# The map's write split in two, and the weighing's products in one piece: a windowed attention block with a depthwise convolution on eight cores

## The chip, the cores and the metric

The kernel runs on all 8 cores of one Trainium2 chip. Each core takes two of the 16 images; the cores share no data. The metric is the device time in microseconds of the slowest core, from its first instruction to its last with what lies around it; each time is a median over runs.

## What is computed

```python
def layer0(x):                       # 16 x 112 x 112 x 96
    xn = layer_norm(x, ln1_g, ln1_b)
    xs = roll(xn, (-3, -3))          # shifted windows of 7 x 7 tokens
    qkv = windows(xs) @ qkv_w + qkv_b
    attn = softmax(q * scale @ k.T + bias + mask)     # 3 heads of 32
    out = (attn @ v) @ proj_w + proj_b                # the weighing, the projection
    x = x + roll(unwindow(out), (3, 3))
    y = gelu(layer_norm(x, ln2_g, ln2_b) @ fc1_w + fc1_b)
    return x + y @ fc2_w + fc2_b
def layer1(x):
    y = relu(x)
    y = depthwise_conv_3x3(y) + dw_bias
    y = y @ pw_kernel + pw_bias      # 96 to 96 channels
    return batch_norm(y)
```

## The kernel before

**Tiles and stages.** A core walks over 32 strips (NS), 16 to an image. A strip is one row of 16 windows, 7 x 112 = 784 tokens. Every engine has a program of its own with a `step(t, phase)` for t from -4 on; the engines meet only at semaphores, and the order inside a step is written out by hand. In step t the strips are staged one behind another: the first norm, q, k and v run ahead of the attention of strip t; the hidden layer and second layer (GELU network) work on strip t - 1; the convolution on strip t - 3; its 1x1 product and the store on strip t - 4. `nth(strip, tiles, tile)` is the count that a semaphore has when a tile of a strip is done, of `tiles` per strip.

**TensorE's step** (L655 on): `queries_keys` (L418 queries, L422 keys, of strip t + 1), `values` (L438), `turn_x1` (L459: transposes of the second norm, two lots), `turn_x` (L592), `pointwise` (L634), then the hidden layer in six parts (`hidden`, L478 to L480, each three products; 448 columns in parts 0 to 2, 336 in parts 3 to 5), with the transposes of the probabilities (`turn_probs`, L530) between parts 2 and 3 and the weighing in two halves (`begin_weighing`, `end_weighing`; both record through `weigh_one`, L540) behind parts 3 and 4. Then come the second layer's first half (L502, L486), the projection (L652), half the scores of the next strip (L376), the second layer's second half and the rest of the scores. Part i of the hidden layer uses one of three banks in turn, and from part 3 on waits for the GELU of part i - 3 (`h_ready`).

**Weighing.** probT holds three groups g, each with the products of two heads: rows 0 to 48 (odd = 0) carry the even half of the windows' pairs and rows 64 to 112 (odd = 1) the odd half. `HEAD_OF[g][odd]` is the head, and the head sets the 32 columns of the array (and the partitions of the output); odd sets the rows and the bank, 5 or 0. A product has 49 rows, 32 columns and streams 49 columns; a strip has 48 of them (24 in each half), and the trace shows each as two records, as most f32 products here. The first half reads groups 0 and 1 and waits for ScalarE's second copy of probT (`pt_ready`); the second reads group 2 too and waits for the third copy. Before, six products in turn are

```python
                    weigh_one(phase, 0, q, side, 0)
                    weigh_one(phase, 0, q, side, 1)
                    weigh_one(phase, 1, q, side, 0)
                    weigh_one(phase, 0, q + 2, side, 0)
                    weigh_one(phase, 0, q + 2, side, 1)
                    weigh_one(phase, 1, q, side, 1)
```

that is heads 1, 0, 2, 1, 0, 2 on rows low, high, low, low, high, high.

**ScalarE's step** starts with `into_map` (L849, L850, L852): the second layer's result of strip t - 1 goes with a bias and ReLU from banks 3 and 4 (`y_tiles`: columns of a window 0 to 3 in bank 3, 4 to 6 in bank 4) into `ymap`, the map that the convolution reads, shifted back by three columns. Three activations write it: 15 windows, then the last window's two pieces. TensorE's queries go to banks 3 and 5 and its keys to bank 4, so both wait for `ymap_ready`. Then come `second_norm` (L772, x1n, waits for GpSimd's offset), `queries` (L735), `keys` (L744), exponentials (L725), copies, GELUs (L794) with the copies of probT (L803) between them, `attention_out` (L817, attnT), `first_norm` (L772, xn) and the load of the exponential's table (L864). In the order around the weighing ScalarE copies groups 0 and 1, applies the GELUs of parts 1 and 2, and copies group 2.

**VectorE** adds the bias to the scores (L1019), takes maxima and sums (L1029, L1037), subtracts for x1T_low (L1084, which TensorE's hidden layer waits for), multiplies the nine taps of the convolution (L1070, L1072), adds x to the projection (L1171) and gathers the norms' statistics (L1091 to L1114). **GpSimd** takes the inverse roots (L1305, rstd), the offset (L1308), the norms' rest (L1316), and subtracts and divides in the softmax (L1284, L1294). **SyncE** loads strips, stores rows, moves keys and copies the map's last two rows into the area below (`move_rows`, L307), behind `ymap_ready`.

Of the kernel before, what the change touches and what calls it, by code (L numbers as in the profile page):

```python
# [95 lines left out]
def swin_conv_kernel(nc, x, by_channel, by_lane, eyes, rel_bias, out):  # L96
# [43 lines left out]
    with ExitStack() as ctx:  # L140
# [122 lines left out]
        def _(sp):  # L263
# [35 lines left out]
            def move_rows(t):  # L299

                s = t - 2
                if not has(s):
                    return
                sp.wait_ge(ymap_ready, nth(s, 1, 0))
# [35 lines left out]
        def _(pe):  # L340
# [69 lines left out]
            def queries_keys(t):  # L410


                if not has(t + 1):
                    return
                pe.wait_ge(xt_ready, nth(t + 1, 2, 1))
                wait(pe, ymap_ready, nth(t - 2, 1, 0))
                for u in range(2):
                    pe.matmul(bank[QB[u]][:, 0:HALF], wqk[:, u, :], xT[:, u * HALF:(u + 1) * HALF],  # L418
                              start=True, stop=True).then_inc(q_psum, 1)
                wait(pe, ymap_ready, nth(t - 2, 1, 0))  # L420
                for u in range(2):
# [20 lines left out]
            def turn_x1(t):  # L442
# [5 lines left out]
                for i, (js, b) in enumerate(((range(4, 7), 2), (range(0, 4), 4))):  # L448
                    if i == 0:
                        pe.wait_ge(s_biased, nth(t, 3, 2))  # L450
                        if not has(t):
                            pe.wait_ge(h_ready, nth(t - 2, 6, 5))
                    else:
                        pe.wait_ge(x1n_ready, nth(t - 1, 1, 0))
                        pe.wait_ge(k_copied, nth(t + 1, 1, 0))
                        if not has(t + 1):
                            pe.wait_ge(ymap_ready, nth(t - 2, 1, 0))
                    for a, j in enumerate(js):
# [84 lines left out]

            tiles = [(q, side) for q in range(2) for side in range(2)]

            def begin_weighing(t, phase):

# [7 lines left out]
                if not has(t - 4):  # L555
                    pe.wait_ge(q_ready, nth(t + 1, 2, 1))
                pe.wait_ge(pt_ready, nth(t, 3, 1))
                for q, side in tiles:
                    weigh_one(phase, 0, q, side, 0)
                    weigh_one(phase, 0, q, side, 1)  # L560
                    weigh_one(phase, 1, q, side, 0)
                    weigh_one(phase, 0, q + 2, side, 0)
                    weigh_one(phase, 0, q + 2, side, 1)
                    weigh_one(phase, 1, q, side, 1)

            def end_weighing(t, phase):

                if not has(t):
                    return
                pe.wait_ge(pt_ready, nth(t, 3, 2))  # L570
                for q, side in tiles:
                    weigh_one(phase, 2, q, side, 0)
                    weigh_one(phase, 2, q, side, 1)
                    weigh_one(phase, 1, q + 2, side, 0)
                    weigh_one(phase, 2, q + 2, side, 0)
                    weigh_one(phase, 2, q + 2, side, 1)
                    mm = weigh_one(phase, 1, q + 2, side, 1)
                mm.then_inc(o_psum, 1)
# [24 lines left out]
            def pointwise(t, phase, i):  # L603
# [15 lines left out]
                if not has(t + 1):  # L619
                    pe.wait_ge(ymap_ready, nth(t - 2, 1, 0))  # L620
                    pe.wait_ge(out_ready, nth(t - 5, 2, 1 if above else i))
                if i == 0 and last:
                    pe.wait_ge(last_tap, 9)
                elif i == 0:
                    if above:

                        pe.wait_ge(wtap_ready, 1)
                        pe.wait_ge(ymap_ready, nth(NS - 1, 1, 0))
                        for row in range(SUMMED_ABOVE, WS):
                            through(strip, row, to(row))  # L630
# [4 lines left out]
                if i == 0 and last:  # L635
                    pe.wait_ge(wtap_ready, 1)
                    pe.wait_ge(ymap_ready, nth(NS - 1, 1, 0))
                    pe.wait_ge(rows_below[strip % 3], 16 * (strip // 3 + 1))
# [17 lines left out]
            def step(t, phase):  # L656
# [28 lines left out]
                turn_probs(t, 2)  # L685
                hidden(t, range(MC, MC + 1))
                begin_weighing(t, phase)
                hidden(t, range(MC + 1, MC + 2))
                end_weighing(t, phase)
                hidden(t, range(MC + 2, 2 * MC))  # L690
# [15 lines left out]
        def _(act):  # L706
# [123 lines left out]

            def into_map(t):

# [3 lines left out]
                s = t - 1  # L836
                wait(act, tap_done, nth(t - 4, 9, 8))
# [5 lines left out]
                act.wait_ge(y_psum, nth(s, 2, 1))  # L843
                src = y_tiles.rearrange("p j (w r) -> p r w j", w=NWIN)
                first_wrapped = WS - SHIFT
                for r0, nr, row in parts:
                    rows = slice(r0, r0 + nr)
                    body = ymap[:, row:row + nr, 1 + SHIFT:1 + SHIFT + TAIL * WS].rearrange("p r (w j) -> p r w j", j=WS)
# [29 lines left out]
            def step(t, phase):  # L878
                if t == NS - 1:

                    second_norm(t)
                    into_map(t)
                else:
                    into_map(t)
                    second_norm(t)
# [29 lines left out]
                first_norm(t + 1, (phase + 1) % UNROLL)  # L915
                load_exp(t + 1)

            steps(act, step, before={-2: first_use, 0: first_map})

        @block.vector  # L920
        def _(dve):
# [125 lines left out]
            def tap(t, phase, i, begin=0, end=WS):  # L1047
# [10 lines left out]
                if i == 0:  # L1058
                    dve.wait_ge(ymap_ready, nth(c + 1, 1, 0))
                    dve.wait_ge(rows_below[c % 3], 16 * (c // 3 + 1))  # L1060
# [56 lines left out]
            def last_tap_of(i):  # L1117

                if i == 0:
                    dve.wait_ge(ymap_ready, nth(NS - NWIN, 1, 0))  # L1120
                else:
# [327 lines left out]
```

## Time and profile before

| | |
|---|---|
| median of 3 runs | 788.43 us (786.89 to 788.66) |
| the profiled execution's own time | 788.86 us |
| its span (core 6, the slowest) | 787.3 us; the cores 781.7 to 787.3 |
| TensorE products | 700.5 us busy, 89% |
| VectorE | 680.8 us, 86% |
| ScalarE | 574.0 us, 73% |
| GpSimd | 455.6 us, 58% |
| mean granted TensorE clock, core 6 | 0.973 |
| chain that ended last | TensorE 45%, VectorE 30%, "issue" 18% |

Times in the rows are microseconds from the start of the span. A row of the timeline gives start, length, engine, line, instruction and tiles, with the number of instructions merged into it; where the engine was idle ahead of it, the idle time and what ended it stand in square brackets. The ends of products are modelled and overlap the next starts, so TensorE's rate is read from starts. PEld rows are weight loads. "Issue" in the chain is time in which the engine waited for nothing that the profile shows.

### The profile page before, as it was taken

What the parts mean: (1) busy time and instruction counts of PE and PEld (TensorE: products, weight loads), DVE (VectorE), ACT (ScalarE), POOL (GpSimd) and SP (SyncE); (2) the same over time, 40 slices, a digit from 0 to 9 for tenths busy, and PEclk for the clock granted to TensorE, in tenths of its full rate; (3) what the DMA queues carried; (4) which work ended last, traced back from release to release, by engine and by line L of the source; (5) the groups of instructions that cost most, each with busy time, mean ns of one, the idle gap of its engine ahead of it and who ended that gap; (6) DMA issues with size and microseconds to landing.
All of it is one profiled execution on the core that took longest, in us unless ns stands there. A gap on an engine that the chain in (4) does not pass through costs nothing.

```text
span 787.3 us, 30025 instructions; the slowest of 8 cores (781.7 to 787.3 us)
## 1 busy us (share of the span) xinstructions
PE 700.5 (89%) x10424; PEld 532.3 (68%) x10424; DVE 680.8 (86%) x1681; ACT 574.0 (73%) x1284; POOL 455.6 (58%) x652
## 2 busy tenths in 40 slices
PE   2779999999999999999989999999999999999787
PEld 2467667776666776766667766666776766677657
DVE  6666489999999999999989899999999999988974
ACT  1556878887777887877778877777887877767551
POOL 3854555666666566566656656666666676633420
PEclk9969999999999999999999999999999999999696
DMA  3000001111111101111111111111101111000001
GB/s 91 28 22 27 22 23 36 34 42 43 28 42 39 37 27 43 42 42 29 37 39 29 40 43 41 28 42 38 38 27 43 43 41 30 22 25 26 22 21 50
DMA packets 18222, 28.08 MB, mean 36 GB/s; under 512 B 5180, under 2 KB 11004, under 8 KB 18076
## 3 DMA queue, kind: packets, MB, share of 16 engines
q1 hardware_dynamic: 17788, 25.47, 11.4%
q8 instruction: 87, 1.43, 0.7%
q10 hardware_dynamic: 288, 0.70, 0.3%
q14 instruction: 59, 0.48, 0.2%
HBM read 10.52 MB, written 9.63 MB: 26 GB/s over the span
## 4 chain that ended last, share of the span: by engine, by line
PE 45%; DVE 30%; issue 18%; ACT 3%; POOL 1%; DVEq 1%; DMA 1%; SPq 0%; ACTq 0%; POOLq 0%
DVE acc L1072 10%; PE psum L486 8%; PE psum L540 7%; PE psum L478 7%; PE psum L530 5%; DVE stats L1091 4%; PE psum L479 4%; PE psum L480 4%; DVE prob L1019 4%; PE psum L652 4%; DVE smax L1029 2%; DVE x1T_low L1084 2%; DVE x L1171 2%; DVE ssum L1037 2%; PE psum L502 2%
## 5 line engine op out<-in xcount | busy, mean ns | idle before, releaser
L1072 DVE SCALAR_TENSOR_TENSOR acc<-ymap,channel_pack,acc 96x784 f32<-96x784 f32 (+4 forms) x347 | 319.2, 923 | 13.4 <-issue 0.3
L1305 POOL TENSOR_TENSOR rstd<-squares,minus_half 112x7 f32<-112x7 f32 x64 | 135.5, 2117 | 82.1 <-DVE squares L1114 82.1
L486 PE MATMUL psum<-hT,lane_pack 128*96 128x336 f32 (+1 forms) x384 | 142.0, 492 | 0.2 <-issue 0.2
L1294 POOL TENSOR_TENSOR prob<-prob,srec 128x392 f32<-128x392 f32 x96 | 81.7, 852 | 51.5 <-DVE srec L1045 47.6
L794 ACT ACTIVATE hT<-psum,bfc 128x448 f32<-128x448 f32 (+1 forms) x192 | 104.6, 578 | 2.5 <-PE psum L480 2.3
L478 PE MATMUL psum<-x1T_high,w_high 128*128 128x448 f32 (+1 forms) x192 | 78.0, 406 | 21.4 <-DVE x1T_low L1084 21.1
L1300 POOL TENSOR_TENSOR sum<-stats 112x7 f32<-112x7 f32 x64 | 19.1, 299 | 131.5 <-DVE stats L1091 131.4
L772 ACT ACTIVATE x1n<-x,offset,rstd 112x96 f32<-112x96 f32 x128 | 49.3, 456 | 48.1 <-POOL offset L1308 48.0
L849 ACT ACTIVATE ymap<-psum,channel_pack 96x735 f32<-96x735 f32 (+2 forms) x34 | 28.5, 838 | 74.9 <-PE psum L486 74.9
L1284 POOL TENSOR_TENSOR prob<-prob,smax 128x392 f32<-128x392 f32 x96 | 79.3, 856 | 0.2
L486 PEld LDWEIGHTS psum<-hT,lane_pack 128*96 128x96 f32 x384 | 56.0, 163 | 30.4 <-issue 15.0
L772 ACT ACTIVATE xn<-x_in,offset,rstd 112x96 f32<-112x96 f32 x128 | 49.3, 456 | 30.9 <-POOL offset L1308 30.9
L418 PE MATMUL psum<-xT,wqk 128*128 128x392 f32 x128 | 51.2, 523 | 22.8 <-ACT ymap L852 21.7
L1171 DVE TENSOR_TENSOR x<-psum,x_in 112x384 f32<-112x384 f32 x64 | 32.4, 508 | 41.0 <-PE psum L652 40.0
L479 PE MATMUL psum<-x1T_low,w_high 128*128 128x448 f32 (+1 forms) x192 | 66.3, 346 | 0.0
L480 PE MATMUL psum<-x1T_high,w_low 128*128 128x448 f32 (+1 forms) x192 | 66.3, 345 | 0.0
L376 PEld LDWEIGHTS psum<-k,qk 32*49 32x49 f32 x3072 | 41.1, 120 | 36.6 <-issue 36.6
L540 PEld LDWEIGHTS psum<-probT,vw 49*32 49x32 f32 x3072 | 50.5, 108 | 16.4 <-issue 16.4
L540 PE MATMUL psum<-probT,vw 49*32 49x49 f32 x3072 | 58.2, 212 | 2.4 <-ACT probT L803 0.9
L1037 DVE TENSOR_REDUCE ssum<-prob 128x8 f32<-128x392 f32 x96 | 52.4, 546 | 8.2 <-ACT prob L725 8.2
L652 PEld LDWEIGHTS psum<-channel_pack,attnT 128*112 128x112 f32 x448 | 50.2, 182 | 13.8 <-issue 13.7
L478 PEld LDWEIGHTS psum<-x1T_high,w_high 128*128 128x128 f32 x192 | 36.6, 191 | 31.9 <-issue 26.3
(115 smaller groups left out, 1578.3 us busy)
## 6 DMA issues: line engine op xcount, KB each, us to landing
out<-o_tile SPq DMA_DIRECT2D x32, 294.0 KB, 2.6
x_in<-x SPq DMA_DIRECT2D x32, 275.6 KB
k<-qk SPq DMA_DIRECT2D x64, 49.0 KB, 1.9
ymap<-ymap SPq DMA_DIRECT2D x32, 85.5 KB, 2.1
x_in<-x SPq DMA_DIRECT2D x32, 10.5 KB
x_in<-x SPq DMA_DIRECT2D x32, 7.9 KB
channel_pack<-by_channel ACTq DMA_DIRECT2D x1, 440.5 KB, 3.8
lane_pack<-by_lane ACTq DMA_DIRECT2D x1, 245.5 KB, 5.2
```

The source lines that it names most:

```text
L478: pe.matmul(to, w1_high[:, rows], x1T_high[:, tokens], start=True, stop=False)
L479: pe.matmul(to, w1_high[:, rows], x1T_low[:, tokens], start=False, stop=False)
L480: pe.matmul(to, w1_low[:, rows], x1T_high[:, tokens], start=False, stop=True).then_inc(h_psum, 1)
L486: return pe.matmul(y_tiles[:, first:first + n], w2[:, m, :], hT[:, m, first * PT_:(first + n) * PT_].rearrange("p (j x) -> p j x", j=n), s ...
L540: return pe.matmul(bank[(5, 0)[odd]][h * HD:(h + 1) * HD, at:at + NT], vw[rows, phase % 2, q, side, h * HD:(h + 1) * HD], probT[rows, g, q ...
L652: mm = pe.matmul(bank[b][0:PT_, a * C:(a + 1) * C], attnT[:, first + a], wproj, start=True, stop=True)
L772: last = act.activation(dst[:, j], src[:, j], ACT.Identity, bias=b["offset"][:, j:j + 1], scale=b["rstd"][:, j:j + 1])
L794: act.activation(hT[:, m, first * PT_:(first + n) * PT_], bank[(2, 4, 1)[m]][:, 0:n * PT_], ACT.Gelu_apprx_tanh, bias=bfc1[:, m:m + 1]).th ...
L1072: last = dve.scalar_tensor_tensor(out=dst, in0=src, scalar=taps[:, i:i + 1], in1=dst, op0=ALU.mult, op1=ALU.add)
L1284: pool.tensor_tensor(p, p, m, ALU.subtract).then_inc(shifted, 1)
L1294: pool.tensor_tensor(p, p, r, ALU.mult).then_inc(p_ready, 1)
L1305: pool.tensor_tensor(b["rstd"][:], b["squares"][:], minus_half[0:PT_], ALU.pow)\
```

## The change

`into_map` now takes a half. Half 0 writes four of a window's seven columns, all 16 windows (448 elements a partition, from bank 3), and is called at the end of ScalarE's step, behind the load of the exponential's table; half 1 writes the other three columns (315 and 21, from bank 4) where `into_map` stood. `ymap_ready` counts two a strip. TensorE's queries wait for half 0 and its keys for half 1; all other readers wait for half 1. The two halves of the weighing become one function, `weigh`, behind part 4 of the hidden layer; it waits for the third copy of probT and runs its 48 products over the three groups innermost: heads 1, 2, 0 on the low rows, then 0, 2, 1 on the high rows.

```diff
@@ queries_keys
-                wait(pe, ymap_ready, nth(t - 2, 1, 0))
+                wait(pe, ymap_ready, nth(t - 2, 2, 0))
                 for u in range(2):
                     pe.matmul(bank[QB[u]][:, 0:HALF], wqk[:, u, :], xT[:, u * HALF:(u + 1) * HALF],
                               start=True, stop=True).then_inc(q_psum, 1)
-                wait(pe, ymap_ready, nth(t - 2, 1, 0))
+                wait(pe, ymap_ready, nth(t - 2, 2, 1))
...
-            def begin_weighing(t, phase):
+            def weigh(t, phase):
...
-                pe.wait_ge(pt_ready, nth(t, 3, 1))
-                for q, side in tiles:
-                    weigh_one(phase, 0, q, side, 0)
...
                 pe.wait_ge(pt_ready, nth(t, 3, 2))
-                for q, side in tiles:
-                    weigh_one(phase, 2, q, side, 0)
-                    weigh_one(phase, 2, q, side, 1)
-                    weigh_one(phase, 1, q + 2, side, 0)
-                    weigh_one(phase, 2, q + 2, side, 0)
-                    weigh_one(phase, 2, q + 2, side, 1)
-                    mm = weigh_one(phase, 1, q + 2, side, 1)
+                for q in range(QUADS):
+                    for side in range(2):
+                        for odd in range(2):
+                            for g in range(HEADS):
+                                mm = weigh_one(phase, g, q, side, odd)
                 mm.then_inc(o_psum, 1)
@@ TensorE's step
-                hidden(t, range(MC, MC + 1))
-                begin_weighing(t, phase)
-                hidden(t, range(MC + 1, MC + 2))
-                end_weighing(t, phase)
+                hidden(t, range(MC, MC + 2))
+                weigh(t, phase)
@@ ScalarE
-            def into_map(t):
+            def into_map(t, half):
...
-                    act.activation(body, src[:, rows, 0:TAIL], ACT.Relu, bias=cols[:, 4:5])
-                    act.activation(ymap[:, row:row + nr, 1 + HW - first_wrapped:1 + HW],
-                                   src[:, rows, TAIL, 0:first_wrapped], ACT.Relu, bias=cols[:, 4:5])
-                    last = act.activation(ymap[:, row:row + nr, 1:1 + SHIFT], src[:, rows, TAIL, first_wrapped:],
-                                          ACT.Relu, bias=cols[:, 4:5])
+                    dst = ymap[:, row:row + nr, 1:1 + HW].rearrange("p r (w j) -> p r w j", j=WS)
+                    if half == 0:
+                        last = act.activation(dst[:, :, :, SHIFT:], src[:, rows, :, 0:WS - SHIFT], ACT.Relu,
+                                              bias=cols[:, 4:5])
+                    else:
+                        act.activation(dst[:, :, 1:, 0:SHIFT], src[:, rows, 0:TAIL, WS - SHIFT:], ACT.Relu,
+                                       bias=cols[:, 4:5])
+                        last = act.activation(dst[:, :, 0, 0:SHIFT], src[:, rows, TAIL, WS - SHIFT:], ACT.Relu,
+                                              bias=cols[:, 4:5])
@@ ScalarE's step
-                    into_map(t)
+                    into_map(t, 1)
                     second_norm(t)
...
                 load_exp(t + 1)
+                into_map(t + 1, 0)
```

TensorE's order around the weighing, before (x1T is the turned second norm of the hidden layer; L530 turns the probabilities, L502 and L486 are the second layer, L652 the projection; each half of the weighing is one product and 23 more):

```order
L478 MATMUL psum<-x1T_high,w_high 128x336 [waits h_ready]
L479 MATMUL psum<-x1T_low,w_high 128x336
L480 MATMUL psum<-x1T_high,w_low 128x336
L540 MATMUL psum<-probT,vw 32x49 [waits v_ready0,v_ready1,xt_ready,out_ready,pt_ready]
L540 MATMUL psum<-probT,vw 32x49 x23
L478 MATMUL psum<-x1T_high,w_high 128x336 [waits h_ready]
L479 MATMUL psum<-x1T_low,w_high 128x336
L480 MATMUL psum<-x1T_high,w_low 128x336
L540 MATMUL psum<-probT,vw 32x49 [waits pt_ready]
L540 MATMUL psum<-probT,vw 32x49 x23
```

and in the changed kernel, where L635 is the projection:

```order
L478 MATMUL psum<-x1T_high,w_high 128x336 [waits h_ready]
L479 MATMUL psum<-x1T_low,w_high 128x336
L480 MATMUL psum<-x1T_high,w_low 128x336
L478 MATMUL psum<-x1T_high,w_high 128x336 [waits h_ready]
L479 MATMUL psum<-x1T_low,w_high 128x336
L480 MATMUL psum<-x1T_high,w_low 128x336
L540 MATMUL psum<-probT,vw 32x49 [waits v_ready0,v_ready1,xt_ready,out_ready,pt_ready]
L540 MATMUL psum<-probT,vw 32x49 x47
L478 MATMUL psum<-x1T_high,w_high 128x336 [waits h_ready]
```

The hidden layer's fifth part, which stood between the halves, now stands ahead of all the weighing, and the wait for the second copy is gone.

ScalarE's order from the norm of x to the queries, before:

```order
L772 ACTIVATE xn<-x_in,offset,rstd 112x96 [waits xt_psum,scale1_ready]
L772 ACTIVATE xn<-x_in,offset,rstd 112x96 x3
L864 ACTIVATE table_load<-table_load 1x1
L849 ACTIVATE ymap<-psum,channel_pack 96x7x105 [waits tap_done,y_psum]
L850 ACTIVATE ymap<-psum,channel_pack 96x7x4
L852 ACTIVATE ymap<-psum,channel_pack 96x7x3
L772 ACTIVATE x1n<-x,offset,rstd 112x96 [waits x1t_psum,scale2_ready]
```

and in the changed kernel (line numbers are lower by 17 to 20):

```order
L752 ACTIVATE xn<-x_in,offset,rstd 112x96 [waits xt_psum,scale1_ready]
L752 ACTIVATE xn<-x_in,offset,rstd 112x96 x3
L847 ACTIVATE table_load<-table_load 1x1
L830 ACTIVATE ymap<-psum,channel_pack 96x7x16x4 [waits tap_done,y_psum]
L833 ACTIVATE ymap<-psum,channel_pack 96x7x15x3 [waits y_psum]
L835 ACTIVATE ymap<-psum,channel_pack 96x7x3
L752 ACTIVATE x1n<-x,offset,rstd 112x96 [waits x1t_psum,scale2_ready]
```

The larger part of the map (16 x 4 columns in 7 rows) has its own wait for the second layer's first half; the part behind the last product shrank from 7 x 105 to 7 x 15 x 3.

## Rows read from the trace of the kernel before

**Rows 1.** The chain of waits, one period: start us, us, what.
```profile
306.14 0.45 PE psum L478
...
309.95 0.89 PE psum L540 x41
...
311.49 0.82 PE psum L540 x48
...
314.86 0.79 PE psum L652 x8
315.74 0.55 DVE x L1171
```

**Rows 2.** Timeline, TensorE and ScalarE around the weighing.
```profile
308.86 0.94 ACT L803 COPY probT<-psum 113x452 f32<-113x452 f32 x2
...
309.57 0.32 PE L480 MATMUL psum<-x1T_high,w_low 128*128 128x336 f32 x1
309.71 1.14 ACT L794 ACTIVATE hT<-psum,bfc 128x448 f32<-128x448 f32 x2
...
309.95 0.89 PE L540 MATMUL psum<-probT,vw 49*32 49x49 f32 x48
...
310.75 0.51 ACT L803 COPY probT<-psum 113x452 f32<-113x452 f32 x1
...
310.76 0.42 PE L478 MATMUL psum<-x1T_high,w_high 128*128 128x336 f32 x1
...
311.18 0.32 PE L480 MATMUL psum<-x1T_high,w_low 128*128 128x336 f32 x1
...
311.42 0.89 PE L540 MATMUL psum<-probT,vw 49*32 49x49 f32 x48
...
312.24 0.42 PE L478 MATMUL psum<-x1T_high,w_high 128*128 128x336 f32 x1
```

**Rows 3.** Timeline, the rest of the loop.
```profile
315.74 1.05 DVE L1171 TENSOR_TENSOR x<-psum,x_in 112x384 f32<-112x384 f32 x2 [1.18 <-PE psum L652]
...
322.44 1.54 ACT L772 ACTIVATE x1n<-x,offset,rstd 112x96 f32<-112x96 f32 x4 [1.37 <-POOL offset L1308]
...
328.82 0.44 PE L478 MATMUL psum<-x1T_high,w_high 128*128 128x448 f32 x1 [0.66 <-DVE x1T_low L1084]
```

**Rows 4.** Timeline, ScalarE's write of the map and what follows.
```profile
319.85 0.87 ACT L849 ACTIVATE ymap<-psum,channel_pack 96x735 f32<-96x735 f32 x1 [2.07 <-PE psum L486]
...
321.20 1.55 PE L418 MATMUL psum<-xT,wqk 128*128 128x392 f32 x4 [0.73 <-ACT ymap L852]
...
323.88 1.04 ACT L735 ACTIVATE qk<-psum,bqkv 128x392 f32<-128x392 f32 x2
...
325.54 0.56 PE L459 MATMUL psum<-eye_pack,x1n 112*96 112x112 f32 x4 [0.23 <-ACT k L744]
```

**Rows 5.** Small products' durations and runs: L540's form, scores (timeline), values (form).
```profile
L540 PE MATMUL psum<-probT,vw x96: 200/203/228, 309.9 to 312.1; 49*32 49x49 f32 x96
...
316.90 0.73 PE L376 MATMUL psum<-k,qk 32*49 32x49 f32 x48
...
L438 PE MATMUL psum<-wv,xT 128*49 128x96 f32 x32 | 1.5, 246 | 0.0
```

**Rows 6.** All waits of one kind: us in total, times, longest us.
```profile
PE psum L418 <- ACT ymap L852: 21.7, 29, 1.2
```

**Rows 7.** Timeline, first step, last step, last write of the map.
```profile
39.70 2.52 PE L540 MATMUL psum<-probT,vw 49*32 49x49 f32 x96
39.83 0.54 ACT L803 COPY probT<-psum 113x452 f32<-113x452 f32 x1 [0.27 <-PE psum L530]
...
739.62 1.36 ACT L803 COPY probT<-psum 113x452 f32<-113x452 f32 x3
...
740.71 2.52 PE L540 MATMUL psum<-probT,vw 49*32 49x49 f32 x96 [0.68 <-ACT probT L803]
...
767.40 0.28 ACT L852 ACTIVATE ymap<-psum,channel_pack 96x9 f32<-96x9 f32 x1
```

More of the change, by code:

```diff
@@ L303, in move_rows @@
                     return
-                sp.wait_ge(ymap_ready, nth(s, 1, 0))
+                sp.wait_ge(ymap_ready, nth(s, 2, 1))
                 last = area_of_strip(s) + (8 if s % NWIN == NWIN - 1 else 7)
@@ L456, in turn_x1 @@
                         if not has(t + 1):
-                            pe.wait_ge(ymap_ready, nth(t - 2, 1, 0))
+                            pe.wait_ge(ymap_ready, nth(t - 2, 2, 1))
                     for a, j in enumerate(js):
@@ L542, in weigh_one @@
                                  probT[rows, g, q, 64 * side:64 * side + NT], start=True, stop=True)
-            tiles = [(q, side) for q in range(2) for side in range(2)]
-            def begin_weighing(t, phase):
+            def weigh(t, phase):
                 if not has(t):
@@ L556, in begin_weighing @@
                     pe.wait_ge(q_ready, nth(t + 1, 2, 1))
-                pe.wait_ge(pt_ready, nth(t, 3, 1))
-                for q, side in tiles:
-                    weigh_one(phase, 0, q, side, 0)
[L560 to L569, printed above, removed]
-                pe.wait_ge(pt_ready, nth(t, 3, 2))
-                for q, side in tiles:
-                    weigh_one(phase, 2, q, side, 0)
-                    weigh_one(phase, 2, q, side, 1)
-                    weigh_one(phase, 1, q + 2, side, 0)
-                    weigh_one(phase, 2, q + 2, side, 0)
-                    weigh_one(phase, 2, q + 2, side, 1)
-                    mm = weigh_one(phase, 1, q + 2, side, 1)
+                pe.wait_ge(pt_ready, nth(t, 3, 2))
+                for q in range(QUADS):
[3 more added lines that the diff above has]
+                                mm = weigh_one(phase, g, q, side, odd)
                 mm.then_inc(o_psum, 1)
@@ L619, in pointwise @@
                 if not has(t + 1):
-                    pe.wait_ge(ymap_ready, nth(t - 2, 1, 0))
+                    pe.wait_ge(ymap_ready, nth(t - 2, 2, i))
                     pe.wait_ge(out_ready, nth(t - 5, 2, 1 if above else i))
@@ L627, in pointwise @@
                         pe.wait_ge(wtap_ready, 1)
-                        pe.wait_ge(ymap_ready, nth(NS - 1, 1, 0))
+                        pe.wait_ge(ymap_ready, nth(NS - 1, 2, 1))
                         for row in range(SUMMED_ABOVE, WS):
@@ L636, in pointwise @@
                     pe.wait_ge(wtap_ready, 1)
-                    pe.wait_ge(ymap_ready, nth(NS - 1, 1, 0))
+                    pe.wait_ge(ymap_ready, nth(NS - 1, 2, 1))
                     pe.wait_ge(rows_below[strip % 3], 16 * (strip // 3 + 1))
@@ L685, in step @@
                 turn_probs(t, 2)
-                hidden(t, range(MC, MC + 1))
-                begin_weighing(t, phase)
-                hidden(t, range(MC + 1, MC + 2))
-                end_weighing(t, phase)
+                hidden(t, range(MC, MC + 2))
+                weigh(t, phase)
                 hidden(t, range(MC + 2, 2 * MC))
@@ L836, in into_map @@
                 s = t - 1
-                wait(act, tap_done, nth(t - 4, 9, 8))
+                if half == 0:
+                    wait(act, tap_done, nth(t - 4, 9, 8))
                 area = area_of_strip(s)
@@ L842, in into_map @@
                     parts = [(0, 7, area + 2)]
-                act.wait_ge(y_psum, nth(s, 2, 1))
+                act.wait_ge(y_psum, nth(s, 2, half))
                 src = y_tiles.rearrange("p j (w r) -> p r w j", w=NWIN)
-                first_wrapped = WS - SHIFT
                 for r0, nr, row in parts:
                     rows = slice(r0, r0 + nr)
-                    body = ymap[:, row:row + nr, 1 + SHIFT:1 + SHIFT + TAIL * WS].rearrange("p r (w j) -> p r w j", j=WS)
-                    act.activation(body, src[:, rows, 0:TAIL], ACT.Relu, bias=cols[:, 4:5])
-                    act.activation(ymap[:, row:row + nr, 1 + HW - first_wrapped:1 + HW],
-                                   src[:, rows, TAIL, 0:first_wrapped], ACT.Relu, bias=cols[:, 4:5])
-                    last = act.activation(ymap[:, row:row + nr, 1:1 + SHIFT], src[:, rows, TAIL, first_wrapped:],
-                                          ACT.Relu, bias=cols[:, 4:5])
+                    dst = ymap[:, row:row + nr, 1:1 + HW].rearrange("p r (w j) -> p r w j", j=WS)
+                    if half == 0:
+                        last = act.activation(dst[:, :, :, SHIFT:], src[:, rows, :, 0:WS - SHIFT], ACT.Relu,
[5 more added lines that the diff above has]
+                                              bias=cols[:, 4:5])
                 last.then_inc(ymap_ready, 1)
@@ L881, in step @@
                     second_norm(t)
-                    into_map(t)
+                    into_map(t, 1)
                 else:
-                    into_map(t)
+                    into_map(t, 1)
                     second_norm(t)
@@ L1058, in tap @@
                 if i == 0:
-                    dve.wait_ge(ymap_ready, nth(c + 1, 1, 0))
+                    dve.wait_ge(ymap_ready, nth(c + 1, 2, 1))
                     dve.wait_ge(rows_below[c % 3], 16 * (c // 3 + 1))
@@ L1119, in last_tap_of @@
                 if i == 0:
-                    dve.wait_ge(ymap_ready, nth(NS - NWIN, 1, 0))
+                    dve.wait_ge(ymap_ready, nth(NS - NWIN, 2, 1))
                 else:
```

## The prediction, as put on record

> **What bounds the kernel now.** I read the chain of waits first, for one period in the middle of the run, then the timeline of that period engine by engine, then the rows of single groups for the rate of small products.
>
> The period is 22.68 us: the first hidden product, which waits for x1T_low, starts at 306.14 and again at 328.82 [rows 1, 3]. 32 strips of about this length make 726 of the 787.3 us of the span; filling and draining are the rest.
>
> The chain [rows 1] goes from TensorE's hidden layer through both halves of the weighing (L540), a part of the hidden layer between them (L478) and the projection (L652) to VectorE's add of x (L1171), and then over VectorE to the next period. TensorE's products of queries (L418) do not stand in it. So every nanosecond that TensorE needs between the first hidden part and the projection is paid once a period, and the wait ahead of L418 is not. The timeline shows the loop behind that [rows 3]: VectorE idles 1.18 us for the projection; ScalarE idles 1.37 us for GpSimd's offset, which is made from that sum's statistics, before it normalises x1; and TensorE idles 0.66 us for x1T_low before the next hidden layer. Delay the projection and these move with it. VectorE is 86% busy but not the bound there: it waits for the projection.
>
> **The second copy and the third.** At the weighing [rows 2], ScalarE copies probT of groups 0 and 1 (ends 309.80), applies two GELUs (309.71 to 310.85, the first over near 310.3), and copies group 2 (310.75 + 0.51 = 311.26). A released TensorE instruction starts some 0.15 us after its releaser ends (309.80 to 309.95). So the first half of the weighing starts at 309.95, right behind the second copy; the second starts at 311.42, right behind the third (311.26 + 0.15 = 311.41), and would have been free to start at 311.18 + 0.15 = 311.33 otherwise. Both bounds are nearly tied.
>
> **The change, part 1: the weighing in one piece.** The weighing of a strip is 48 products, which the trace shows as 96 records, two a product; its halves have 48 records each. All 96 now wait for the third copy. ScalarE's order ahead of that copy is unchanged, and the timeline marks no idle time of ScalarE from its norm of x1 to that copy, so the weighing starts where its second half starts today: at 311.42 of this period. What is pulled ahead of it is one part of the hidden layer (L478 to L480, three instructions, 0.57 us: 310.76 to 311.18 and 0.15 behind it [rows 2]). That buys nothing, because this part waits for the GELU that frees its bank (`h_ready` of i - 3, the first of those two GELUs, over near 310.3): it can run from about 310.45 to 311.0, and TensorE then idles 0.4 us for the copy. Ahead of it TensorE idles too, from about 309.72 (309.57 + 0.15) to 310.45, where the first 48 records stood: about 0.7 + 0.4 us in all. So the whole price is: 96 records behind 311.42 in place of 48.
>
> What do they take? The 48 take 0.89 us with the last one's 0.20 [rows 2, 5], so (0.89 - 0.20)/47 = 14.7 ns from start to start, and the next kind of instruction follows 0.82 us after the first start (311.42 to 312.24), which is 0.69 + 0.13. 96 at 14.7 ns would be 1.40 + 0.13 = 1.53 us: **+0.71 us**. But their order changes too. Today a product returns to the tile of the array (rows and columns) that the one three earlier used: the fourth of six to the first's, the fifth to the second's. In the new order six products in turn use six tiles: heads 1, 2, 0 on the lower rows, then 0, 2, 1 on the upper ones. The scores (L376) are the nearest row for such an order: their six products in turn also use six tiles, with neighbours in the same columns, and 48 records take 0.73 us [rows 5], so (0.73 - 0.20)/47 = 11.3 ns. 96 at that rate: 1.07 + 0.13 = 1.20, **+0.38 us**. The scores have other shapes (32 rows, 49 columns), the weighing its own (49 rows, 32 columns), so one row speaks for each end; I take the middle, 13.0 ns: 1.24 + 0.13 = 1.37, **+0.55 us** a period. The periods with both an old hidden layer and a weighing are t = 1 to 30, 30 of them: 30 x 0.55 = **+16.5 us** (11.4 to 21.3 by the two rows).
>
> The end I hold for the slow side comes from the value products (L438) [rows 5]: all of them share their rows, and neighbours differ in columns, as three in a row do now. 32 records take 1.5 us, the last 0.25: (1.5 - 0.25)/31 = 40 ns each with 96 columns streamed, so about 20.5 ns for 49 (an estimate, by the ratio). 96 records at 20.5: 1.95 + 0.13 = 2.08, +1.26 a period, +38 us.
>
> **Part 2: the map in two parts.** Today three activations follow TensorE's last y product: the first from 319.85, 735 elements in 0.87 us, and L418 starts at 321.20, released by the last, after 0.73 us of idling [rows 4], 21.7 us over all in 29 waits [rows 6]. After: the larger part (448 per partition, bank 3) runs at ScalarE's end of step, where ScalarE idled; behind the last y product come 315 and 21. By 0.87 us for 735 and 0.28 for 9 [rows 4, 7] an element costs 0.81 ns, so these last 0.53 and about 0.29 us; they overlap a little and end near 320.6 in place of 321.05 or so. Queries' products need only the first part, so their wait goes and they start about 0.7 us sooner. What is late next: ScalarE copies q only at 323.88, behind the four norms that wait for GpSimd until 322.44, and TensorE's second x1 transposes wait for ScalarE's copy of k (0.23 us at 325.54) [rows 4]. So the 0.7 us is handed to that wait, which grows to about 0.9. Credit: **0**. ScalarE loses no time it needs: the new first part costs about 0.6 us where ScalarE had 2.07 us of idle time ahead of the map. SyncE's copy of the two rows below starts 0.5 us sooner, and nobody waits for it; it still waits for the second part, as VectorE's tap 0 does. If that cover were gone, the credit would be 0.73 a period.
>
> **Ends.** In the first and last step the weighing already runs as 96 records in a row, and now starts behind the third copy (39.83 + 0.54 + 0.15 = 40.52 against 39.70; 739.62 + 1.36 + 0.15 = 741.13 against 740.71) [rows 7]: +0.8 and +0.4 us. The last map write ends at 767.40 + 0.28 [rows 7]; with four sevenths of it done ahead of the last y product it ends about 0.7 us sooner, and the write before saves up to 0.5. These cancel: **0**.
>
> Sum: 788.86 + 16.5 = 805.4 us for an execution like the profiled one, which is 0.43 above the median of 788.43; so **805 us**.
>
> **The Trainium skill against this order.** The value products' weight loads run in all four row groups, one each 40 ns, while a product lasts 246 ns [rows 5]: they do overlap running products in the same rows. The Trainium skill, page "TensorE: Matmul & The Clock Gate", section "Part 3: Packing small matmuls — row/col tiling", says that a weight load overlaps running products only where the row group differs. The trace does not bear it out here. By that rule this order is the worse one (four of six neighbours share rows, two of six before) and the sum would be that of rival 1.
>
> **Rivals.**
> 1. *Row bunching.* Three products in turn on the same 64 rows queue on each other and the other rows lie idle. Price above: up to +38 us, 827 us; half of it 818 or so. For it: the old order alternates rows more. Against: scores of neighbouring columns run at 11 ns.
> 2. *Six tiles at once.* Today a tile takes its next record on average after 14.7 x 3 = 44 ns. If that alone set the rate, six tiles would take one each 7.3 ns: 0.69 + 0.13 = 0.82, just today's 0.82. Then the change is nothing, 789 us. Against: the scores already use six tiles and reach 11.3.
> 3. *The map's wait was on the path* (faster). If TensorE's stretch from L418 to L478 is what sets x1T_low, 29 waits of 0.73 go: -21, with +16.5 or +11 beside it: 779 to 784 us. It decides from the point where TensorE's two later waits in that stretch (0.23 for k, 0.66 for x1T_low) would be nil. Both are there every period, and the chain passes L418 by.
> 4. *The change doesn't delay the weighing*, because ScalarE reaches the third copy earlier. Its program is the same up to there, so I give it no more than a part of rival 2's chance.
>
> **Numbers.** Forecast (798 to 811) 0.72, rival 1 0.13, rivals 2 and 4 0.08, rival 3 0.07. The range leaves out rival 3, most of 2, and the far end of 1: 796 to 820. A measurement of this kernel can tell some 0.2% (1.6 us) from no change. Slower by more: 0.72 + 0.13 + 0.02 = 0.87; within: 0.05; faster: 0.08.
>
> **What would show it.** In the profile after: one block of 96 records of L540 a period that starts some 0.15 us behind the third copy and lasts 1.2 to 1.6 us; TensorE idle ahead of the hidden part at the GELU, and ahead of L540 at the third copy; the period longer by 0.4 to 0.7 us; ScalarE's attnT waiting that much longer for L540; no wait of L418 for ymap, and a wait of about 0.9 us for k at the second x1 transposes. A period that grows by over 1 us with L540 over 1.9 says rival 1. A period shorter than 22.68 us says rival 3, and the zero for the map would be the wrong step.

## The result: 0.9% slower

The median of eight runs is 797.05 us for the changed kernel and 788.54 for the kernel before. These medians take in disturbed runs; the ratio without them is 1.0086, 95% interval 1.0061 to 1.0112. That is 6.8 us slower (0.0086 x 788.5; interval 4.8 to 8.8). The forecast was 16.5 us slower, 805 us, with a range of 796 to 820; by the ratio the kernel is at 795.3 us. The sign is right, the size is 2.4 times too large.

The profiled execution of the changed kernel (798.11 us, span 796.2 us on core 7) has the structure that the prediction described. First the timeline around the weighing, which answers to [rows 2]:

```profile
307.80 0.45 PE L478 MATMUL psum<-x1T_high,w_high 128*128 128x448 f32 x1 [0.66 <-DVE x1T_low L1068]
...
311.21 0.32 PE L480 MATMUL psum<-x1T_high,w_low 128*128 128x336 f32 x1
311.37 1.14 ACT L774 ACTIVATE hT<-psum,bfc 128x448 f32<-128x448 f32 x2
...
312.14 0.39 PE L478 MATMUL psum<-x1T_high,w_high 128*128 128x336 f32 x1 [0.61 <-ACT hT L774]
...
312.42 0.51 ACT L783 COPY probT<-psum 113x452 f32<-113x452 f32 x1
...
313.07 1.08 PE L540 MATMUL psum<-probT,vw 49*32 49x49 f32 x96 [0.23 <-ACT probT L783]
314.08 0.42 PE L478 MATMUL psum<-x1T_high,w_high 128*128 128x336 f32 x1
314.25 0.87 ACT L797 COPY attnT<-psum 96x392 f32<-96x392 f32 x2 [0.46 <-PE psum L540]
...
316.54 1.52 PE L635 MATMUL psum<-channel_pack,attnT 128*112 128x96 f32 x14
```

TensorE waits for the GELU ahead of the fifth hidden part (0.61 us) and for the third copy ahead of the weighing (0.23 us). The weighing starts 5.27 us behind the period's first hidden product (307.80 to 313.07); in the kernel before, its second half started 5.28 us behind that product (306.14 to 311.42). What differs from the forecast is the block itself: 96 records in 1.08 us, which is (1.08 - 0.20)/95 = 9.3 ns each, and 1.01 us to the next instruction (313.07 to 314.08). 0.82 us stood there before, 1.37 was forecast. So a period pays 1.01 - 0.82 = 0.19 us for the longer block, not 0.55.

The map, in the same profile, answers to [rows 4]:

```profile
319.33 0.68 ACT L830 ACTIVATE ymap<-psum,channel_pack 96x448 f32<-96x448 f32 x1
...
321.70 0.58 ACT L833 ACTIVATE ymap<-psum,channel_pack 96x315 f32<-96x315 f32 x1 [1.69 <-PE psum L486]
322.16 0.25 ACT L835 ACTIVATE ymap<-psum,channel_pack 96x21 f32<-96x21 f32 x1
322.25 1.58 PE L418 MATMUL psum<-xT,wqk 128*128 128x392 f32 x4
...
324.28 1.54 ACT L752 ACTIVATE x1n<-x,offset,rstd 112x96 f32<-112x96 f32 x4 [1.86 <-POOL offset L1292]
...
327.38 0.56 PE L459 MATMUL psum<-eye_pack,x1n 112*96 112x112 f32 x4 [1.00 <-ACT k L724]
```

L418 has lost its wait, and the transposes of x1 wait 1.00 us for k in place of 0.23. The list of all waits says the same over the whole run; 21.7 us at L418 [rows 6] are gone, and about as much has come at L459, where 6.8 us stood:

```profile
ACT x1n L752 <- POOL offset L1292: 59.5, 31, 6.6
...
DVE x L1155 <- PE psum L635: 46.9, 33, 7.0
...
PE psum L459 <- ACT k L724: 27.6, 28, 1.1
```

**Where the 6.8 us went.** I split every core's span at GpSimd's first and last x1n: fill, 31 periods, drain. The median period is 22.85 us against 22.67 on all cores: 30 x 0.18 = 5.4 us. The mean over the eight cores of the 31 periods is 706.6 us against 699.7, so 6.9: 1.5 us more than the regular difference, from a few long periods that the kernel before does not have. The fill is 0.6 us shorter and the drain 0.8 us, so the mean span grows by 5.4 us (784.4 to 789.8).

The time is that of the slowest core. In the two profiled executions the slowest cores take 787.3 us (core 6) and 796.2 us (core 7). That is 8.9 us: 6.6 in the periods (701.4 and 708.0), 2.9 in the drain (34.5 and 37.4), and 0.5 back in the fill. On core 7 the granted clock is at its lower level from 776.8 us to the end. So 5.4 us are the block's length; the rest comes from long periods and from the slowest core's drain.

There are ten long periods, of two kinds. Four, near 95 us on cores 0, 2, 6 and 7, last 23.9 us with a mean clock of 0.93 and without a stop. Six hold a stop of TensorE, and in two of these six the clock falls as well. One of those two, of 26.09 us on core 0, holds this:

```profile
472.35 1.08 PE L540 MATMUL psum<-probT,vw 49*32 49x49 f32 x96 [0.23 <-ACT probT L783]
474.95 0.46 PE L478 MATMUL psum<-x1T_high,w_high 128*128 128x336 f32 x1 [1.51 <-issue]
```

TensorE waits 1.51 us for nothing that the profile names ("issue"), right behind the fast block, and then its granted clock is at the lower level (1.2 in place of 2.4 GHz) for 3.4 us. The windows of the same core show it as a mean:

```profile
440.00:460.00 20.00, 18.08 (x287) 1.00 0.13 38
460.00:480.00 20.00, 16.00 (x209) 0.91 0.09 27
480.00:500.00 20.00, 17.55 (x307) 1.00 0.15 42
```

(columns: stretch, length, TensorE's busy time and records, granted clock, share of DMA, GB/s). In the kernel before the longest stop in issue is 0.24 us, on one core, and no period between the first and the last is below full clock.

### The profile page after: what moved, and what is told of

Read it like the earlier page. It is cut to its first block, busy times and chain, and to the rows that moved or that the text cites. A ratio compares the mean times of both kernels' runs of the same rounds, so it can differ in the third digit from the quotient of the medians.

```text
span 796.2 us, 30025 instructions; the slowest of 8 cores (784.6 to 796.2 us)
## 1 busy us (share of the span) xinstructions
PE 684.9 (86%) x10424; PEld 517.7 (65%) x10424; DVE 680.4 (85%) x1681; ACT 577.3 (72%) x1284; POOL 454.2 (57%) x652
## 3 DMA queue, kind: packets, MB, share of 16 engines
q8 instruction: 87, 1.43, 0.7%
## 4 chain that ended last, share of the span: by engine, by line
PE 34%; DVE 29%; issue 21%; ACT 11%; POOL 2%; DMA 1%; DVEq 1%; ACTq 1%; SPq 0%; POOLq 0%
DVE acc L1056 9%; PE psum L486 7%; PE psum L478 5%; PE psum L540 4%; DVE stats L1075 4%; ACT hT L774 4%; PE psum L635 4%; DVE prob L1003 4%; PE psum L480 3%; PE psum L479 3%; ACT probT L783 3%; DVE x1T_low L1068 2%; DVE x L1155 2%; DVE smax L1013 2%; DVE ssum L1021 2%
## 5 line engine op out<-in xcount | busy, mean ns | idle before, releaser
L486 PE MATMUL psum<-hT,lane_pack 128*96 128x336 f32 (+1 forms) x384 | 141.9, 492 | 0.0
L486 PEld LDWEIGHTS psum<-hT,lane_pack 128*96 128x96 f32 x384 | 56.0, 163 | 29.9 <-issue 14.6
L1155 DVE TENSOR_TENSOR x<-psum,x_in 112x384 f32<-112x384 f32 x64 | 32.5, 508 | 48.0 <-PE psum L635 46.9
L459 PE MATMUL psum<-eye_pack,x1n 112*96 112x112 f32 x224 | 33.7, 270 | 33.3 <-ACT k L724 27.6
L635 PEld LDWEIGHTS psum<-channel_pack,attnT 128*112 128x112 f32 x448 | 51.5, 186 | 13.9 <-issue 13.8
L833 ACT ACTIVATE ymap<-psum,channel_pack 96x315 f32<-96x315 f32 (+2 forms) x34 | 19.2, 564 | 54.2 <-PE psum L486 54.2
L617 PE MATMUL psum<-wpw,acc 128*112 128x96 f32 x442 | 52.2, 272 | 1.9 <-DVE acc L1056 1.7
L1003 DVE TENSOR_TENSOR prob<-psum,table 128x392 f32<-128x392 f32 x96 | 50.7, 555 | 3.0 <-PE psum L376 2.9
```

What stands on the lines that cost most here:

```text
L486: return pe.matmul(y_tiles[:, first:first + n], w2[:, m, :], hT[:, m, first * PT_:(first + n) * PT_].rearrange("p (j x) -> p j x", j=n), s ...
L635: mm = pe.matmul(bank[b][0:PT_, a * C:(a + 1) * C], attnT[:, first + a], wproj, start=True, stop=True)
L1003: dve.tensor_tensor(prob[:, at, 0:NT], bank[g][:, 0:PAIRS * NT].rearrange("p (a m) -> p a m", m=NT), bias[:, at], ALU.add).then_inc(s_bias ...
```

## The experiments

Eight more kernels were run; b1, b2 and c1 once each. "Period" is the median distance of GpSimd's x1n from strip to strip, "sum" the 31 periods as a mean over the cores.

| kernel | ratio to before | period | block of L540, records | sum |
|---|---|---|---|---|
| before | | 22.67 | 0.89 twice, 48 each | 699.7 |
| the change | 1.0086 (1.0061 to 1.0112) | 22.85 | 1.08, 96 | 706.6 |
| a1: map alone | 0.998 (0.9957 to 1.0002) | 22.67 | 0.89 twice | 699.1 |
| a3: weighing alone | 1.014 (1.011 to 1.017) | 22.85 | 1.08 | 707.5 |
| a2: one piece, old order | 1.0213 (1.0181 to 1.0245) | 23.22 | 1.45 | 715.6 |
| a4: third copy first | 0.9849 (0.9817 to 0.9882) | 22.28 | 1.08 | 687.9 |
| c2: a4 with the old order | 1.0012 (0.9993 to 1.0031) | 22.64 | 1.45, 96 | 698.7 |
| b1: six tiles, rows alternate | (one run: 797.62 us) | 22.85 | 1.09 | 705.9 |
| b2: rows outermost | (one run: 817.53 us) | 23.22 | 1.46 | 722.2 |
| c1: weighed twice | (one run: 902.26 us) | 23.72 without a stop | 1.95, 192 | 808.6 |

### a1: the map alone

```diff
@@ against the changed kernel
-                hidden(t, range(MC, MC + 2))
-                weigh(t, phase)
+                hidden(t, range(MC, MC + 1))
+                begin_weighing(t, phase)
+                hidden(t, range(MC + 1, MC + 2))
+                end_weighing(t, phase)
...
```

> The changed kernel with the old weighing in two halves; only the map is written in two parts. Theory (the map's wait is off the path): the period stays 22.68 us, L418 no longer waits for the map, the wait for ScalarE's copy of k at the second x1 transposes grows from 0.23 to about 0.9 us, ratio to before 1.000 (0.998 to 1.001, the ends may give 1 us). Rival (the map's wait was on the path and part of its gain hides the weighing's loss): ratio 0.980 to 0.990.

Measured: 0.998, the interval includes 1; period 22.67 us. The wait moved as forecast:

```profile
PE psum L459 <- ACT k L744: 27.7, 28, 1.1
```

So the map's wait was off the path: its 21.7 us bought nothing in the middle. The drain became 1.1 us shorter in the mean (32.3 against 33.4 us), which fits the two shorter map writes there, but drains differ by more than that between cores of one kernel.

### a3: the weighing alone

The kernel before with only `weigh` and its place from the change.

> The kernel before with the weighing in one piece in the new order; the map as before. Theory: the whole loss is here, ratio to before about 1.007 to 1.010 with a period of 22.85 us, L540's 96 records in 1.08 us, 0.73 us of waiting for the map at L418 as before. Rival (the two parts of the change help or hurt each other): ratio clearly off that of the full change, by 0.3% or more.

Measured: period 22.85 us as forecast, sum 707.5 us, near the full change's 706.6. But the ratio is 1.014, outside the 1.007 to 1.010. The periods do not hold that difference; the drain does. It takes 35.8 us in the mean of the cores and 40.0 on the slowest, against 32.5 and 37.4 in the full change. On that slowest core the granted clock stays at its lower level for the last 20 us:

```profile
775.00:780.00 5.00, 3.58 (x24) 0.76 0.18 49
780.00:785.00 5.00, 5.00 (x26) 0.50 0.10 32
785.00:790.00 5.00, 4.15 (x20) 0.50 0.00 0
790.00:795.00 5.00, 5.00 (x26) 0.50 0.20 60
795.00:800.00 5.00, 1.35 (x8) 0.50 0.19 60
```

In the mean of the eight cores 14.6 us of the drain are at the lower level here, and 8.9 in the full change, where the slowest core has 19.4 of them and core 0 runs at 1.00 until 785.8. So the rival (the two parts touch each other) is right in the total and not in the period: with the map in one part, more of the drain fell into the lower clock. Whether that is the map's doing or how TensorE's waits happen to fall there, this one profile of each kernel doesn't settle.

### a2: one piece, old order

```diff
-                for q in range(QUADS):
-                    for side in range(2):
-                        for odd in range(2):
-                            for g in range(HEADS):
-                                mm = weigh_one(phase, g, q, side, odd)
+                for q, side in [(q, side) for q in range(2) for side in range(2)]:
+                    weigh_one(phase, 0, q, side, 0)
+                    weigh_one(phase, 0, q, side, 1)
+                    weigh_one(phase, 1, q, side, 0)
+                    weigh_one(phase, 0, q + 2, side, 0)
+                    weigh_one(phase, 0, q + 2, side, 1)
+                    weigh_one(phase, 1, q, side, 1)
...
```

> The changed kernel with its 48 products in the old kernel's order (first half's 24, then second half's 24, in one piece). Theory (the new order makes the products faster and pays back most of the loss): 96 records at 14.7 ns, block about 1.60 us long with the last record, period 22.85 + 0.52 = 23.37 us, ratio to before 1.026 to 1.030. Rival (a block of 96 runs faster in any order, or the halves were slow for their switches to other shapes): block 1.1 us, ratio 1.007 to 1.010.

```profile
409.85 1.45 PE L540 MATMUL psum<-probT,vw 49*32 49x49 f32 x96 [0.24 <-ACT probT L792]
```

The block takes 1.45 us, (1.45 - 0.20)/95 = 13.2 ns a record, and the period is 23.22 us: 0.37 us more than the full change, just what the block grew by. The rival falls: the rate hangs on the order. The ratio 1.0213 is below the 1.026 that was expected, because even the old order is faster in one block (13.2 ns) than in two of 48 (14.7). This is the change that the prediction's upper row priced: +0.55 us a period in fact (22.67 to 23.22), where 14.7 ns gave +0.71.

### b1 and b2: what makes the order fast

```diff
@@ b1: six tiles in turn, rows alternate, no neighbours in the same columns
-                        for odd in range(2):
-                            for g in range(HEADS):
-                                mm = weigh_one(phase, g, q, side, odd)
+                        for g, odd in ((0, 0), (0, 1), (1, 0), (2, 1), (2, 0), (1, 1)):
+                            mm = weigh_one(phase, g, q, side, odd)
@@ b2: all products on the low rows, then all on the high ones
-                for q in range(QUADS):
-                    for side in range(2):
-                        for odd in range(2):
+                for odd in range(2):
+                    for q in range(QUADS):
+                        for side in range(2):
```

> The changed kernel, with the six products in turn on six tiles as now, but heads 1, 0, 2, 1, 0, 2 on rows low, high, low, high, low, high: rows alternate, and no two neighbours share columns. Theory 1 (what counts is how soon a tile is used again): 96 records in about 1.08 us (9.3 ns), period 22.85 us. Theory 2 (three products on the same rows over three column groups run together, and a change of rows costs): 14.7 ns or more, block 1.6 us, period 23.3 us or more.

> The changed kernel, with all 24 products on the low rows first and then the 24 on the high rows, heads 1, 2, 0, 1, 2, 0: a tile is used again by the third product after it, and neighbours always share rows. Theory 1 (what counts is how soon a tile is used again): 14.7 ns a record as in the old order, block about 1.6 us, period 23.3 us. Theory 2 (same rows over three column groups run together): 9.3 ns or less, block 1.0 to 1.1 us, period 22.85 us or less. The value products' 20.5 ns would give a block of 2.1 us.

b1, then b2:

```profile
401.26 1.09 PE L540 MATMUL psum<-probT,vw 49*32 49x49 f32 x96 [0.23 <-ACT probT L782]
```

```profile
414.42 1.46 PE L540 MATMUL psum<-probT,vw 49*32 49x49 f32 x96 [0.23 <-ACT probT L783]
```

Theory 1 holds on both sides, though b2's rate is 13.3 ns where 14.7 was expected. With six tiles in turn, rows may alternate or not: 9.4 (b1) and 9.3 ns (the change). With a tile used again by the third product after it, as all are in b2 and four of six in a2, rows may be shared or mixed: 13.3 and 13.2 ns. "Run together over three column groups" does not describe what helps. In b2 neighbours share rows within each half, and in a2 they mostly do not (two of six do), and both run alike. By the rule of the Trainium skill, page "TensorE: Matmul & The Clock Gate", section "Part 3: Packing small matmuls — row/col tiling", that a weight load overlaps running products only in another row group, b2 would be the slower; 13.3 against 13.2 ns does not bear that out. Rival 1 (row bunching, 20.5 ns) is gone with it.

One thing is not separated. `HEAD_OF` and `odd` set the tile of the array and, with it, the bank and the partitions that a product writes. So the runs show that using the same tile and place of output again soon is slow; they do not tell which of the two it is.

### c1: the block doubled

```diff
-                for q in range(QUADS):
+                for twice in range(2):
+                    for q in range(QUADS):
...
```

> The changed kernel with all 48 products of the weighing issued twice in a row (the second pass writes the same values), 192 records in the block. Theory (each further record costs 9.3 ns at any length, and TensorE's time there is paid once a period): period 22.85 + 96 x 0.0093 = 23.74 us, and the block lasts 1.97 us. Rival (the block has a start of about 0.14 us in it, and the steady rate is 7.8 ns): block 1.83 us, period 23.60 us. If the period grew by under 0.5 us, the time there would not be on the path.

Two blocks of core 1:

```profile
405.03 1.95 PE L540 MATMUL psum<-probT,vw 49*32 49x49 f32 x192 [0.23 <-ACT probT L784]
406.91 0.42 PE L478 MATMUL psum<-x1T_high,w_high 128*128 128x336 f32 x1
...
428.80 1.76 PE L540 MATMUL psum<-probT,vw 49*32 49x49 f32 x172 [0.24 <-ACT probT L784]
433.04 0.55 PE L540 MATMUL psum<-probT,vw 49*32 49x49 f32 x20 [2.48 <-issue]
433.52 0.65 PE L478 MATMUL psum<-x1T_high,w_high 128*128 128x336 f32 x1
```

Where nothing breaks in, 192 records take 1.95 us, (1.95 - 0.20)/191 = 9.2 ns, with no start cost in the block, and such periods are 23.72 us long: +0.87 for 96 more records, nearly the 0.89 expected. TensorE's time there is paid in full. But only 5 to 8 of the 31 periods of a core are so. In 17 to 20 TensorE stops inside L540 for about 2 us of "issue", here after 172 records, and most of those have a granted clock of 0.94 or 0.88 as a mean and last 27 to 29 us. That makes 902 us, where 30 x 0.87 on the 797 would have made 823. The profile's page lists 111 transfers of instructions on queue q8, 1.82 MB, for 6,144 more instructions (3,072 records and their weight loads); the changed kernel has 87 of 1.43 MB:

```profile
q8 instruction: 111, 1.82, 0.8%
```

That is one more transfer, of 16,384 bytes, per 256 more instructions. The trace's records of q8 tie the stops to these transfers. All 193 stops of over 0.4 us on the eight cores end 1.2 to 1.6 us after a q8 transfer has landed, and the six of the changed kernel end 1.2 to 1.7 us after one; a random moment of c1 between 60 and 850 us lies 1.2 to 1.65 us behind such a landing in about 6% of cases. So TensorE goes on in step with the landing of these transfers. That it had run out of instructions in the dense block is the reading that fits; no run varied the supply.

### a4 and c2: the third copy first

```diff
@@ ScalarE's step
-                    gelus(t + 1, range(1, MC))
                     probs_turned(t + 1, 2)
-                    gelus(t + 1, range(MC, MC + 1))
-                    gelus(t + 1, range(MC + 1, MC + 2))
+                    gelus(t + 1, range(1, MC))
+                    gelus(t + 1, range(MC, MC + 1))
                     attention_out(t + 1)
+                    gelus(t + 1, range(MC + 1, MC + 2))
@@ TensorE's step
-                hidden(t, range(MC, MC + 2))
+                hidden(t, range(MC, MC + 1))
                 weigh(t, phase)
+                hidden(t, range(MC + 1, MC + 2))
```

> The changed kernel with ScalarE's third copy of probT right behind the first two (the two GELUs after it), and the weighing ahead of the hidden layer's fifth part. Theory (the loss is the wait for the third copy, and the new order is faster): the weighing starts about 1.0 us sooner within the period, TensorE idles 0.6 to 0.7 us ahead of it and no longer at the GELU, period 22.40 to 22.55 us, ratio to before 0.990 to 0.996. Rival (something else sets the time, as the hidden layer's last parts behind the later GELUs): period 22.7 to 22.9, ratio 1.000 to 1.009.

> The kernel with the third copy first and the weighing in one piece ahead of the hidden layer's fifth part (the one that ran 1.5% faster), but with the products in the old order. Theory (order and place add up): the block grows from 1.08 to 1.45 us and the period from 22.28 to 22.65 us, ratio to before 0.998 to 1.002. Rival (there TensorE has idle time that hides a slower block): period 22.3 to 22.4 us, ratio 0.985 to 0.990.

a4's rows:

```profile
412.49 0.44 PE L478 MATMUL psum<-x1T_high,w_high 128*128 128x448 f32 x1 [0.66 <-DVE x1T_low L1069]
415.22 1.36 ACT L784 COPY probT<-psum 113x452 f32<-113x452 f32 x3
416.70 0.98 PEld L540 LDWEIGHTS psum<-probT,vw 49*32 49x32 f32 x96 [0.74 <-issue]
416.73 1.08 PE L540 MATMUL psum<-probT,vw 49*32 49x49 f32 x96 [0.50 <-ACT probT L784]
420.67 1.52 PE L635 MATMUL psum<-channel_pack,attnT 128*112 128x96 f32 x14
```

and the projection in the kernel before, in the period that starts at 306.14:

```profile
314.70 1.52 PE L652 MATMUL psum<-channel_pack,attnT 128*112 128x96 f32 x14
```

The weighing starts 4.24 us behind the first hidden product in place of 5.27, right behind the copy (415.22 + 1.36 + 0.15 = 416.73), and the wait at the GELU is gone. The projection starts at 8.18 us in the period, where it stood at 8.56 before (306.14 to 314.70 in that timeline) and at 8.74 in the change (307.80 to 316.54). The period is 22.28 us and the ratio 0.9849, both better than was expected (22.40 to 22.55, 0.990 to 0.996): this version beats both kernels, by 1.5% over the kernel before. With the old order in its place (c2) the period is 22.64 us and the ratio 1.0012, so the six-tile order is worth 0.36 us a period and the new place about 0.58 (23.22 in a2 to 22.64). The new place is three moves at once (the copy, the hidden layer's fifth part, and ScalarE's `attention_out`), which were not tried one by one. The theory of both runs holds; its rival, hidden idle time, falls.

## Why the prediction was wrong, point by point

- **What bounds the kernel**: right. A change of the block's length by 0.37 us (a2 against the change) or 0.87 us (c1) comes back in the period to within 0.02 us, and removing 21.7 us of waits elsewhere (a1) leaves it at 22.67 us.
- **When the weighing starts**: right. It is bound by the third copy, 5.27 us into the period against 5.28; the fifth hidden part waits for the GELU as said. a4 shows it from the other side: pull the copy ahead, and the block comes 1.03 us sooner.
- **How long the block takes: this is the step that failed.** I put "the middle, 13.0 ns" between 11.3 (the scores' row) and 14.7 (the old order's). Measured: 9.3 ns, below both ends. The term was +0.55 us a period, 16.5 us over 30; it measured +0.18 to 0.19 us, 5.4 us over 30. The idea behind the lower end was right (tiles used again later run faster: b1, b2, a2), but a row with other shapes is a neighbour and no bound. Nothing in the trace showed that the scores' 11.3 ns is the least that this form can reach. What limits the scores was not tried. The upper end was wrong for a smaller reason: it was taken from blocks of 48, and in one block of 96 the same order takes 13.2.
- **Rival 2** was nearer than its 0.08. It had the right direction, and 7.3 ns for it; the truth lay midway between that and the row I trusted. Its mechanism is half of it: a tile that takes a record each 40 to 44 ns with three in turn takes one each 56 ns with six (9.3 x 6), so something else limits there, and no run shows what.
- **Rival 1**: half of its 38 us would be 808 us, not 818.
- **The map, credit 0**: right for the period (a1: 22.67 us), with the wait at L459 growing to 1.00 us where 0.9 was said. **Ends, 0**: not settled. The fill and the drain came out 1.4 us shorter together in the mean, and a3, with the weighing alone, is 0.5% slower than the full change, mostly in the drain. The drains scatter from 29 to 40 us with the clock.
- **Not foreseen**: about 1.5 us of the mean of the cores from periods with a stop in issue, a lower clock, or both, and a slowest core whose drain is 4.9 us above the mean of the cores, where it was 1.1 above it before.

## What to carry to other kernels

Price a block of small products like these by how many other tiles of the array come before the same tile (and its place of output) again, not by whether neighbours share rows, and take a rate from a row of another shape as a neighbour, leaving room below it as well as above. When two waits on one engine are nearly tied, merging the work behind the later one costs about what stood behind the earlier one (0.55 us a period in a2, of 0.71 forecast for that order). Look first for the producer's order: here moving one copy ahead of two GELUs, with what hangs on it, turned a loss of 0.9% into a gain of 1.5%. A wait that is long and frequent, as the 21.7 us for the map, is worth nothing while the same engine waits later in the loop for something that does not depend on it.

## What the runs showed of the hardware

- Records of 49 x 32 weights and 49 columns: 9.2 to 9.4 ns from start to start when six tiles take turns, 13.2 to 13.3 when three do, 14.7 in blocks of 48 with three. The rows and columns of neighbours made no difference over 0.1 ns.
- With the weighing in one block TensorE stops in "issue". With 96 records at 9.3 ns it does so for 0.8 to 1.5 us once or twice a run on five of eight cores (the change) and six (a3); with 13.2 ns for 0.4 to 0.7 us on five (a2) and for 0.4 to 1.1 us on six (c2); with 192 records for about 2 us in 17 to 20 of 31 periods (c1). b2 has no such stop over 0.3 us, nor has the kernel before or a1, with two blocks of 48.
- In c1 all 193 stops over 0.4 us end 1.2 to 1.6 us after a transfer of 16,384 bytes of instructions has landed on q8.
- The granted clock falls to its lower level for 3.4 us behind two of the six stops of the change. It also falls with no such stop: near 100 us on four cores of the change and, with the period at 22.67 us, on one core of a1. In b2, with the block at 13.3 ns and 23.22 us a period, two to six of the periods between the first and the last on each core run at a mean clock of 0.93 or less, most of them 24.9 us long. The kernel before has none.
